# Reordering the phases with an MLP up product: turns and their copies at the head, up product ahead of the value products, copy of Q ahead of the table load

### What is the reference?

```python
h = _ln(x)
qkv = (h @ Wqkv + bqkv).reshape(Bx, Nx, 3, H, D)
q, k, v = (qkv[:, :, 0], qkv[:, :, 1], qkv[:, :, 2])
x = x + (_sdpa(q, k, v).reshape(Bx, Nx, C) @ Wos + bos)      # L3_SELF
h = _ln(x)
q = (h @ Wq + bq).reshape(Bx, Nx, H, D)
kv = (context @ Wkv + bkv).reshape(Bx, Mx, 2, H, D)
k, v = (kv[:, :, 0], kv[:, :, 1])
x = x + (_sdpa(q, k, v).reshape(Bx, Nx, C) @ Woc + boc)      # L3_CROSS
h = _ln(x)
x = x + (jax.nn.gelu(h @ W1 + b1, approximate=True) @ W2 + b2)
```

### What does the change do?

In phases with an MLP up product (the other phases keep their order):

- ScalarE: the copies of the turned attention and of the turned rows come first, then Exp of the second half of unit j-1, the gelus, the copies of K, V and Q, and Exp of the first half of unit j. Before, the second-half Exp came first, and the copies of K, V and Q after the first-half Exp. As the table for Exp is loaded ahead of the first Exp that follows a gelu, the copies now stand ahead of that load.
- TensorE: the turns come right after the MLP down product, ahead of the scores; the up product comes ahead of the values.

```diff
@@ scalar @@
                 for j in PHASES:
-                    if exists(j - 1):
-                        exps(j - 1, 1)
-                    if exists(j + OUT):
-                        copy_attention(j + OUT)
-                    if turns_of(j):
-                        copy_turned(j)
                     if has_mlp(j + MLP_UP):
+                        if exists(j + OUT):
+                            copy_attention(j + OUT)
+                        if turns_of(j):
+                            copy_turned(j)
+                        if exists(j - 1):
+                            exps(j - 1, 1)
                         gelus(j + MLP_UP)
-                    if exists(j):
-                        exps(j, 0)
-                    if exists(j + QKV) and not is_rope(j + QKV):
-                        copy_rows(j + QKV)
...
+                        if exists(j + QKV) and not is_rope(j + QKV):
+                            copy_rows(j + QKV)
+                        if exists(j):
+                            exps(j, 0)
...
+                    else:
...
@@ tensor @@
                 for j in PHASES:
-                    if has_mlp(j + MLP_OUT):
-                        mlp_down(j + MLP_OUT)
-                    if exists(j):
-                        scores(j)
-                    if exists(j - 1):
-                        transposes(j - 1, 1)
-                    if exists(j + OUT):
-                        turn_attention(j + OUT)
-                    if turns_of(j):
-                        turns(j)
-                    if exists(j + OUT):
-                        project(j + OUT)
-                    if exists(j + VALUES):
-                        values(j + VALUES)
                     if has_mlp(j + MLP_UP):
+                        if has_mlp(j + MLP_OUT):
+                            mlp_down(j + MLP_OUT)
+                        if exists(j + OUT):
+                            turn_attention(j + OUT)
+                        if turns_of(j):
+                            turns(j)
+                        if exists(j):
+                            scores(j)
+                        if exists(j - 1):
+                            transposes(j - 1, 1)
+                        if exists(j + OUT):
+                            project(j + OUT)
                         mlp_up(j + MLP_UP)
+                        if exists(j + VALUES):
+                            values(j + VALUES)
+                        if exists(j):
+                            transposes(j, 0)
+                        if exists(j + QKV):
+                            pe.wait_ge(turned_copied, phases_with_h_turns(j))
+                            qkv(j + QKV)
...
+                    else:
...
```

More of the change, by code:

```diff
@@ L633, in _ @@
                 for j in PHASES:
-                    if exists(j - 1):
-                        exps(j - 1, 1)
-                    if exists(j + OUT):
-                        copy_attention(j + OUT)
-                    if turns_of(j):
-                        copy_turned(j)
-                    if has_mlp(j + MLP_UP):
-                        gelus(j + MLP_UP)
-                    if exists(j):
-                        exps(j, 0)
-                    if exists(j + QKV) and not is_rope(j + QKV):
-                        copy_rows(j + QKV)
-                    for i in ctx_steps_of(j):
-                        if not ctx_roped(i):
-                            copy_ctx(i)
+                    if has_mlp(j + MLP_UP):
+                        if exists(j + OUT):
[4 more added lines that the diff above has]
+                            exps(j - 1, 1)
+                        gelus(j + MLP_UP)
+                        if exists(j + QKV) and not is_rope(j + QKV):
+                            copy_rows(j + QKV)
+                        if exists(j):
+                            exps(j, 0)
+                        for i in ctx_steps_of(j):
+                            if not ctx_roped(i):
+                                copy_ctx(i)
+                    else:
+                        if exists(j - 1):
+                            exps(j - 1, 1)
+                        if exists(j + OUT):
+                            copy_attention(j + OUT)
+                        if turns_of(j):
+                            copy_turned(j)
+                        if exists(j):
+                            exps(j, 0)
+                        if exists(j + QKV) and not is_rope(j + QKV):
+                            copy_rows(j + QKV)
+                        for i in ctx_steps_of(j):
+                            if not ctx_roped(i):
+                                copy_ctx(i)
             @block.tensor
@@ L859, in _ @@
-                    if exists(j + VALUES):
-                        values(j + VALUES)
-                    if has_mlp(j + MLP_UP):
-                        mlp_up(j + MLP_UP)
[L863 to L872, removed]
+                    if has_mlp(j + MLP_UP):
+                        if has_mlp(j + MLP_OUT):
+                            mlp_down(j + MLP_OUT)
+                        if exists(j + OUT):
+                            turn_attention(j + OUT)
+                        if turns_of(j):
+                            turns(j)
+                        if exists(j):
+                            scores(j)
+                        if exists(j - 1):
+                            transposes(j - 1, 1)
+                        if exists(j + OUT):
+                            project(j + OUT)
+                        mlp_up(j + MLP_UP)
+                        if exists(j + VALUES):
+                            values(j + VALUES)
+                        if exists(j):
+                            transposes(j, 0)
+                        if exists(j + QKV):
+                            pe.wait_ge(turned_copied, phases_with_h_turns(j))
+                            qkv(j + QKV)
+                        for i in ctx_steps_of(j):
+                            make_ctx(i)
+                        for layer in V_BIAS:
+                            if j == FOLD_AT[layer]:
+                                fold_bias(layer)
+                    else:
+                        if has_mlp(j + MLP_OUT):
+                            mlp_down(j + MLP_OUT)
+                        if exists(j):
+                            scores(j)
+                        if exists(j - 1):
+                            transposes(j - 1, 1)
+                        if exists(j + OUT):
+                            turn_attention(j + OUT)
+                        if turns_of(j):
+                            turns(j)
+                        if exists(j + OUT):
+                            project(j + OUT)
+                        if exists(j + VALUES):
+                            values(j + VALUES)
+                        if exists(j):
+                            transposes(j, 0)
+                        if exists(j + QKV):
+                            pe.wait_ge(turned_copied, phases_with_h_turns(j))
+                            qkv(j + QKV)
+                        for i in ctx_steps_of(j):
+                            make_ctx(i)
+                        for layer in V_BIAS:
+                            if j == FOLD_AT[layer]:
+                                fold_bias(layer)
```

### Where does the old version spend its time?

One profiled execution on the slowest core, in us unless ns is written; L12 is line 12 of the kernel. 1 busy time (PEld: TensorE's weight loads), 2 busy tenths in 40 slices (PEclk: granted clock), 3 DMA queues, 4 the chain that ended last, 5 costly groups with the idle time before them and its releaser, 6 DMA issues.

```text
span 380.5 us, 17035 instructions; the slowest of 8 cores (373.2 to 380.5 us)
## 1 busy us (share of the span) xinstructions
PE 314.0 (83%) x7296; PEld 228.2 (60%) x7296; DVE 263.4 (69%) x691; ACT 224.2 (59%) x531; POOL 180.3 (47%) x355
## 2 busy tenths in 40 slices
PE   2868998978888888889889888889998988877764
PEld 1334665655766766655666655666776666665653
DVE  2464467667758777974688988768877889866611
ACT  3232355556887887345454434788899553588762
POOL 2223244433666564413144255777875655564332
PEclk9995799999999999999999999999999999999999
DMA  7998000000000000000000000000000000000000
GB/s 173 315 316 284 19 3 3 3 3 3 3 2 3 3 4 2 3 3 3 3 3 4 3 4 2 4 2 3 3 3 3 4 3 4 3 10 16 9 9 21
DMA packets 5833, 12.07 MB, mean 32 GB/s; under 512 B 1024, under 2 KB 3840, under 8 KB 5632
## 3 DMA queue, kind: packets, MB, share of 16 engines
q1 hardware_dynamic: 4896, 10.75, 9.2%
q10 hardware_dynamic: 864, 0.25, 0.3%
HBM read 10.47 MB, written 0.52 MB: 29 GB/s over the span
## 4 chain that ended last, share of the span: by engine, by line
PE 54%; ACT 25%; DVE 9%; issue 5%; POOL 3%; DMA 3%; SPq 1%; DVEq 0%; ACTq 0%; POOLq 0%
PE ps_scores_t L808 11%; ACT probs L629 9%; PE ps_back L749 9%; PE ps_scores L679 7%; PE ps_hidden L715 7%; ACT gelu L623 7%; PE ps_back L694 6%; ACT L629 5%; DMA w_ctx<-in_w_ctx 3%; PE ps_hidden L798 3%; PE ps_wide L771 2%; DVE x L942 2%; DVE row_max L993 2%; PE ps_back L729 2%; PE ps_hidden L789 2%
## 5 line engine op out<-in xcount | busy, mean ns | idle before, releaser
L629 ACT ACTIVATE probs<-ps_scores_t 128x512 f32<-128x512 f32 x112 | 66.9, 597 | 107.2 <-PE ps_scores_t L808 106.8
L993 DVE TENSOR_REDUCE row_max<-ps_scores 128x8 f32<-128x512 f32 x112 | 76.0, 679 | 25.8 <-PE ps_scores L679 25.6
L808 PE MATMUL ps_scores_t<-ident,shifted 128*128 128x128 f32 x448 | 73.3, 287 | 8.4 <-ACT probs L629 3.6
L998 DVE TENSOR_TENSOR shifted<-ps_scores,row_max 128x512 f32<-128x512 f32 x112 | 77.4, 691 | 3.9
L808 PEld LDWEIGHTS ps_scores_t<-ident,shifted 128*128 128x128 f32 x448 | 48.8, 142 | 33.7 <-issue 31.2
L679 PE MATMUL ps_scores<-k_slots,q_rows 32*32 32x256 f32 x1792 | 55.6, 391 | 0.3 <-issue 0.3
L694 PE MATMUL ps_back<-w_qo,attn_t 128*128 128x128 f32 x112 | 27.3, 326 | 27.8 <-ACT attn_t L577 24.0
L500 POOL TENSOR_TENSOR k_slots<-k_self,slot_mask 128x512 f32<-128x512 f32 x24 | 25.0, 1040 | 47.2 <-ACT k_self L587 36.2
L694 PEld LDWEIGHTS ps_back<-w_qo,attn_t 128*128 128x128 f32 x112 | 16.9, 190 | 40.2 <-ACT attn_t L577 34.5
L729 PE MATMUL ps_back<-w_mlp,gelu 128*128 128x128 f32 x192 | 27.5, 286 | 13.3 <-ACT gelu L623 12.2
L623 ACT ACTIVATE gelu<-ps_hidden,vecs 128x128 f32<-128x128 f32 x96 | 27.4, 368 | 13.1 <-PE ps_hidden L715 13.1
(11 more groups left out here) (100 smaller groups left out, 538.5 us busy)
## 6 DMA issues: line engine op xcount, KB each, us to landing
v_ctx<-in_c_sides SPq DMA_DIRECT2D x8, 576.0 KB, 18.1
w_mlp<-in_w_mlp SPq DMA_DIRECT2D x3, 512.0 KB, 16.1
rows<-in_rows SPq DMA_DIRECT2D x1, 1024.0 KB, 15.3
w_qo<-in_w_qo SPq DMA_DIRECT2D x7, 128.0 KB, 16.3
ctx_t<-in_ctx SPq DMA_DIRECT2D x1, 512.0 KB, 8.3
w_ctx<-in_w_ctx SPq DMA_DIRECT2D x1, 512.0 KB, 10.0
out<-x SPq DMA_DIRECT2D x8, 64.0 KB, 1.6
w_self<-in_w_self SPq DMA_DIRECT2D x3, 128.0 KB, 11.0
```

Source lines behind the costliest of these rows:

```text
L629: nc.scalar.activation(probs[:, 4 * u:4 * u + 4, :], ps_scores_t[:, :] .rearrange("p (h t) -> p h t", t=P), ACT.Exp, scale=SCALE).then_inc ...
L808: ins = nc.tensor.transpose(ps_scores_t[:, q * P:(q + 1) * P], shifted[:, n % 2, u, q * P:(q + 1) * P], ident[:, :])
L993: v.tensor_reduce(row_max[:, HALF_HEADS * u:HALF_HEADS * (u + 1)].rearrange("p (g s) -> p g s", s=SLOTS), half(ps_scores, u), AX_X, ALU.ma ...
L998: v.tensor_tensor(shifted[:, n % 2, u, :].rearrange("p (g s k) -> p g s k", s=SLOTS, k=LEN), half(ps_scores, u), row_max[:, HALF_HEADS * u ...
```

### How fast was the old version?

| what | time |
|---|---|
| median of 3 runs (lowest, highest) | 381.18 us (379.34, 382.62) |
| profiled execution: its time, span of the core shown | 382.33 us, 380.5 us |
| busy in the span: TensorE, VectorE, ScalarE, GpSimd | 83%, 69%, 59%, 47% |
| ScalarE table loads for Gelu and for Exp | 22 and 21, each 1.283 us |
| ScalarE idle ahead of the gelus, until the up product | 13.1 us in all, 23 times |
| chain that ended last: TensorE, ScalarE, VectorE | 54%, 25%, 9% |
| gelu to gelu, phases with rotary Q (118.35 to 125.30 us) | 6.95 us |
| gelu to gelu, phases that copy K, V and Q (275.94 to 283.05 us) | 7.11 us |
| gelu to gelu, L2 phases that copy Q alone (246.66 to 254.04 us) | 7.38 us |
| copies of K, V and Q of one phase on ScalarE | 286.00 to 287.19 us |

### What did the forecast say?

A ring from down product through x and attn to the next down product was to bind at 6.28 us; 10.4 us gained less 1.5 us lost, less 1 us for filling and draining, gave 373 us (366 to 380).

### Faster or slower?

The edit cost 1.2% of the run time.

The changed kernel took 385.83 us (median of 5 runs, 385.47 to 387.57) against 381.92 us before (5 runs): the ratio is 1.0124, 95% interval 1.0076 to 1.0172. It is slower by 1.2%, where 373 us was forecast. The ratio is of fast runs only, which leaves out the profiled run (385.47 us), whose cores 4 to 7 were in the median over 1% longer than cores 0 to 3, at a lower granted clock.

What follows compares the result with a forecast made beforehand.

Steps and rivals of the forecast that it cites:

- the sum: Over the phases with an MLP up product: 10.4 us gained less 1.5 us lost, 8.9 us gained in all.
- filling and draining: Allowance of 1 us taken off the 8.9 us gain for filling and draining.
- The gain of a steady phase with rotary Q: A phase with rotary Q takes 6.95 us; put at 6.28 us after the change, about 0.65 us gained.
- The ring that was to become the limit: Down product to x, to the end of attn, to the next down product: 1.19 + 5.09 = 6.28 us a phase.
- Phases that copy Q alone, and phases that copy nothing: Given the same 0.65 us gain as rotary Q phases: 16 phases together, 10.4 us.
- The five phases with K, V and Q: Copies of 1.2 us stand between Q product and table load: about 7.4 us against 7.11, 1.5 us lost in all.
- The risk named: Q product ends later than the gelus in all 14 phases with copies, each losing 0.8 us: about 388 us.
- ScalarE's waits: In a rotary Q phase, idle 0.81 us for second-half transposes and 0.41 us for the up product, both filled.

### Why was the prediction wrong?

The forecast was 373 us (366 to 380); the kernel took 385.83 us, and slower instead of faster.

- **The step that failed: the sum was made of steady phases, the three first phases of the stretches counted among them, and filling and draining was put at 1 us with no row to show it.** The measured outcome was decided where the three stretches of phases with an MLP up product begin, and where the second ends. On one core, phases 11, 35 and 51 (the first of each stretch) and 43 and 44 (behind the second) lost 8.9 us, against 5.6 us gained everywhere else. In a first phase, turns at the head of TensorE's list wait, for attn in phase 35 (1.70 us), for attn and normalised rows in phase 51 (1.29 and 0.89 us), for ScalarE's copy of context values out of their bank in phase 11 (1.44 us), and the scores, which could run, wait with them. In phase 43 TensorE waits 1.74 us on all cores for an Exp that stands behind the copies and the table load of phase 42; with these copies behind the Exp it waits 0.20 us, and phases 43 and 44 took 11.3 us and not 14.0. With the order of before in the three first phases alone the kernel took 382.5 us; with the copies of phase 42 behind the Exp as well it took 379.1 us, 0.64% (0.29 to 0.99%) under the kernel before. That is the cause shown: same new order in 20 phases, other ends. That the turns' place is the main part of it in phases 35 and 51 is shown by the kernel with the turns behind the scores everywhere: 5.43 and 5.41 us there, where the changed kernel took 8.25 and 6.66 us; phase 11 came back in part (7.10 to 6.07 us).
- **The old order in the first phases moves part of the loss into the second ones.** First and second phase together took 11.9, 11.7 and 11.5 us in the three stretches before, 13.8, 15.0 and 13.3 us in the changed kernel, and still 13.2, 12.2 and 12.5 us in the kernel of 379.1 us.
- **The price of idling was not only the wait.** TensorE's granted clock fell to 0.50, the lower of its two levels (1.2 GHz), behind these waits on most cores, mostly for some 3 us, at most for some 12 us. One execution shows both cases: phase 35 took 8.25 us on a core whose clock fell, 6.69 us on one whose clock stayed at 1.00, and 5.07 us in the kernel before. The Trainium skill, page "TensorE: Matmul & The Clock Gate", part 1, has the array at half rate when it has been idle and at full rate when it has been busy; the trace agrees on these two levels, 0.50 and 1.00. The wait by itself does not say on which cores the clock falls: with the same waits in phase 51 it fell on five cores and stayed on three, in phase 43 it fell on seven and stayed on one, and in phase 11 it stayed on all. What decides it stays open.
- **The gain of a steady phase with rotary Q was put at 0.65 us; it was 0.03 us (6.95 to 6.92).** The ring that was to become the limit did: down product, x, VectorE's work on the next unit, attn, next down product, which waits for attn. It was put at 6.28 us. In the changed kernel it took 6.92 us: 5.50 us from x to the end of attn where 5.09 was taken from the old order, 0.26 us from there to the next down product where nothing was, and 1.16 us to x. The 0.4 us more is one instruction, `pre_mean_sq`, as the timeline of a rotary phase on core 2 shows:

```profile
120.09 0.29 DVE L1071 TENSOR_TENSOR x<-ps_back,x_bias 128x128 f32<-128x128 f32 x1 [0.70 <-PE ps_back L743]
...
120.44 1.04 POOL L500 TENSOR_TENSOR k_slots<-k_ctx,slot_mask 128x512 f32<-128x512 f32 x1
120.88 0.62 DVE L955 SCALAR_TENSOR_TENSOR pre_mean_sq<-pre_mean_var 128x1 f32<-128x1 f32 x1
...
125.30 0.29 DVE L1049 TENSOR_TENSOR attn<-ps_back,recip 128x128 f32<-128x128 f32 x1
...
125.85 0.35 PE L743 MATMUL ps_back<-w_mlp,gelu 128*128 128x128 f32 x1 [1.34 <-DVE attn L1049]
```

- **Phases that copy Q alone, and phases that copy nothing, gained in part.** Phases 37, 54 and 55 gained 0.58, 0.47 and 0.53 us, near the 0.65 us forecast, and phases 13 and 53 0.28 us each; phases 12 and 36 gained nothing (6.62 to 6.66 and 6.59 to 6.70 us) and phase 52 lost 0.48 us, as the start of their stretch still ran out in them. On one core the table's rows behind the first phases gained 4.4 us, but 2.4 us of that came in phases 19 and 56, behind the steady ones. The steady phases gained 2.1 us, where 8.9 us was forecast: with nothing lost at the ends the sum would still have been too large.
- **The five phases with K, V and Q were to lose 1.5 us; they gained 0.3 us** (35.90 to 35.56 us for phases 38 to 42). The last two of them are a little slower, as was forecast for all (7.15 to 7.30 and 6.59 to 6.76 us), but the first two gained 0.22 and 0.39 us. Copies ahead of the load pay there: behind the Exp again, with the rest of the change kept, the five phases took 39.4 us and the kernel 388.6 us, as the turns then waited 1.24 us for the copy of Q.
- **The risk named was not the one that came.** It had the Q product late for the copies in all phases with copies, at 0.8 us each, and the kernel at 388 us. ScalarE did wait for it, 0.35 us in each of the five phases with K, V and Q, and that was not where the time was lost; that 388 us lies near the measured time is chance.
- **Right:** ScalarE's waits were filled (gelus for the up product: 13.1 us before, 3.2 us after), and another ring then set the pace.

### What carries over to other kernels?

An order that is best in the steady state of a software pipeline can be the worst in the phase in which its stretch begins or ends: add up those phases one by one, and try the old order in them if it costs more. Add up the phase behind as well, as part of the loss can move there. Ahead of moving a stage to the head of an in-order engine, ask when its operands come in the first phase, and what stands behind it. As here, a short idle time of TensorE can cost twice: once as the wait, and again as slower products behind it.

### What did the runs show of the hardware?

A small VectorE instruction seems to be held up by GpSimd. The row of `pre_mean_sq` above (128x1 elements) took 0.62 us, and it ended as the 1.04 us product of `k_slots` on GpSimd ended (121.50 and 121.48). On the eight cores of the changed kernel, 48 of the 64 such instructions began while that product had 0.54 to 0.61 us still to run, and took 0.55 to 0.63 us; the other 16 met no such product and took 0.22 us. In the kernel before all took 0.22 us, since there the product was about over when they began (core 0, timeline of GpSimd and VectorE):

```profile
127.54 1.04 POOL L500 TENSOR_TENSOR k_slots<-k_ctx,slot_mask 128x512 f32<-128x512 f32 x1
128.48 0.22 DVE L916 SCALAR_TENSOR_TENSOR pre_mean_sq<-pre_mean_var 128x1 f32<-128x1 f32 x1
```

The Trainium skill, page "GPSIMD Engine Reference", section "Key points", says that GpSimd shares its interfaces to SBUF with VectorE, with contention for VectorE instructions that read two inputs from SBUF; this instruction does, and the 0.62 against 0.22 us agree. That the one was caused by the other is read from these times; no run here moved the product alone.
